# Node records gathered two tiles ahead and stored partition first, in a graph network's first table stage

### Which function is being tuned?

```python
k = typed_linear(x, ntype, Wk); q = typed_linear(x, ntype, Wq); v = typed_linear(x, ntype, Wv)   # by node type
kT = jnp.einsum('nhd,htdo->nhto', k, Watt)          # one K row and one V row for each node and edge type
vT = jnp.einsum('nhd,htdo->nhto', v, Wmsg)
a = jnp.einsum('ehd,ehd->eh', kT[src, :, etype], q[dst]) * pri[:, etype].T / SQRT_D
att = edge_softmax(a, dst, n)
hag = segment_sum((vT[src, :, etype] * att[:, :, None]).reshape(-1, 128), dst, n)
h = silu(typed_linear(hag, ntype, Wa)); h = h * alpha + x * (1 - alpha); h = layernorm(h) * g + b
# after two layers: out = layernorm(x + (h @ ff_w + ff_b))
```

### What was edited?

The gathers of a group's records are issued `NODES_AHEAD` = 2 tiles before the tile that takes them, where it was 1. The records are stored to `node_d` with the partition as the slow index, so that each partition's 49 records are one run of 1568 bytes, where it was 49 runs of 32 bytes. The gather's index follows: node n = 128 k + p lies at row 49 p + k, worked out by three small VectorE operations in the preparation into a new tile, `info_i`.

```diff
--- before.py
+++ after.py
@@ -72,6 +72,7 @@
 KEPT = 40
 FRING = 9
 XG = 4
+NODES_AHEAD = 2
 MID = ("skip", "gate", "edge", "const", "maxima", "first", "sel", "turn", "carry", "carried", "v", "ready", "exp", "across",
        "spread", "spreadc", "lo", "loT", "scan", "sums", "rest", "back", "used", "end", "rec", "store", "w", "blank")
 BIG = 1.0e30
@@ -139,6 +140,7 @@
     slow_r = sb(whole, "slow_r", [1, NCH + 2], I32)
     last_i = sb(whole, "last_i", [P, NG], I32)
     node_i = sb(whole, "node_i", [P, NS], I32)
+    info_i = sb(whole, "info_i", [P, NS], I32)
     piece_i = sb(whole, "piece_i", [P, NS, NPC], I32)
     qrow_i = sb(whole, "qrow_i", [P, NS], I32)
     part_i = sb(whole, "part_i", [P, NS], I32)
@@ -304,6 +306,8 @@
     count_g = sb(pre, "count_g", [NK, P])
     scan_g = sb(pre, "scan_g", [NK, P])
     tile_n = sb(pre, "tile_n", [NK, P])
+    high_n = sb(pre, "high_n", [P, NS], I32)
+    low_n = sb(pre, "low_n", [P, NS], I32)
     rank_ps = ps(pre, "rank_ps", [P, 512])
     turn_ps = ps(pre, "turn_ps", [P, 2, 512])
     count_ps = ps(pre, "count_ps", [NK, 512])
@@ -322,6 +326,7 @@
             "load", "rank", "rankp", "out", "fill", "ew", "w"))
         s_load2, s_ready, s_turn, s_turned, s_dve, s_pe, s_out2, s_span, s_fast, s_base, s_win = (prep_sem("p3_" + n) for n in (
             "load", "ready", "turn", "turned", "dve", "pe", "out", "span", "fast", "base", "win"))
+        s_halves = prep_sem("p3_halves")
 
         @block.gpsimd
         def _(pool):
@@ -525,6 +530,11 @@
             for q in range(NPC):
                 dve.tensor_scalar(piece_i[:, :, q], sorted_info[:, :, 0], float(NPC), float(q), ALU.mult, ALU.add)
             dve.tensor_copy(type_c[:], sorted_info[:, :, 1]).then_inc(s_sorted, 1)
+            dve.wait_ge(s_sorted, 1)
+            dve.tensor_scalar(high_n[:], node_i[:], P.bit_length() - 1, None, ALU.logical_shift_right)
+            dve.tensor_scalar(low_n[:], node_i[:], P - 1, None, ALU.bitwise_and).then_inc(s_halves, 1)
+            dve.wait_ge(s_halves, 1)
+            dve.scalar_tensor_tensor(info_i[:], low_n[:], float(NK), high_n[:], ALU.mult, ALU.add)
             dve.wait_ge(s_base, 64)
             dve.tensor_tensor(window_bf[:], rank_g[:], base_g[:].unsqueeze(2).broadcast_to([GT, NG, P]), ALU.subtract).then_inc(s_win, 1)
 
@@ -817,7 +827,7 @@
             def _(sp):
                 if not l:
                     sp.wait_ge(s_node, 1)
-                    sp.dma_start(node_d.rearrange("(k p) f -> p k f", p=P), info[:]).then_inc(s_rec, 16)
+                    sp.dma_start(node_d.rearrange("(p k) f -> p k f", p=P), info[:]).then_inc(s_rec, 16)
                     sp.wait_ge(s_rec, 16)
 
             @block.gpsimd
@@ -854,7 +864,7 @@
                         pool.wait_ge(s_row, g - 1)
                     for k in range(g * GP, (g + 1) * GP):
                         pool.indirect_dma_start(out=node_info[:, k, :], out_offset=None, in_=node_d,
-                                                in_offset=bass.IndirectOffsetOnAxis(ap=node_i[:, k:k + 1], axis=0),
+                                                in_offset=bass.IndirectOffsetOnAxis(ap=info_i[:, k:k + 1], axis=0),
                                                 bounds_check=NPAD - 1, oob_is_err=False).then_inc(s_inf[g % 2], 16)
 
                 def beside(n):
@@ -862,7 +872,7 @@
                     for k in range(EDGES_AT[n], EDGES_AT[n + 1]):
                         gather_edges(k)
                     for g in range(NGP):
-                        if n == ROWS_AT[g] - 1:
+                        if n == ROWS_AT[g] - NODES_AHEAD:
                             gather_nodes(g)
                         if n == ROWS_AT[g]:
                             scatter_kept_q(g)
```

### What did one profiled run look like?

One profiled execution on the slowest core, in us unless ns is written; L12 is line 12 of the kernel. 1 busy time (PEld: TensorE's weight loads), 2 busy tenths in 40 slices (PEclk: granted clock), 3 DMA queues, 4 the chain that ended last, 5 costly groups with the idle time before them and its releaser, 6 DMA issues. The chain is left out here.

```text
span 5631.4 us, 75141 instructions
## 1 busy us (share of the span) xinstructions
PE 3851.0 (68%) x19201; PEld 2860.3 (51%) x19202; DVE 3630.1 (64%) x6614; ACT 1617.0 (29%) x4029; POOL 3768.3 (67%) x3911
## 2 busy tenths in 40 slices
PE   1878856666666666666579996666666666666655
PEld 1323336655566555555433334555565655555544
DVE  3554457666666666666556666666666666666657
ACT  0544521111111111111266663111111111111137
POOL 5556447777777777777533335777777777777766
PEclk8888877777777777777688988777777777777766
DMA  8989966666667666666668996666667666666651
GB/s 131 367 352 367 377 237 188 191 193 191 191 190 191 195 191 191 192 191 190 170 282 367 377 384 204 191 191 190 191 190 191 191 190 191 190 192 191 191 144 39
DMA packets 411597, 1233.45 MB, mean 219 GB/s; under 512 B 169344, under 2 KB 222333, under 8 KB 360242
## 3 DMA queue, kind: packets, MB, share of 16 engines
q0 software_dynamic: 200944, 849.07, 46.4%
q1 hardware_dynamic: 121238, 148.25, 12.8%
q10 hardware_dynamic: 89300, 234.78, 11.0%
HBM read 573.24 MB, written 730.34 MB: 231 GB/s over the span
## 5 line engine op out<-in xcount | busy, mean ns | idle before, releaser
L1215 POOL DMA_INDIRECT kv_e<-table_d,row_s x1568 | 1484.3, 947 | 504.9 <-issue 482.7
L1215 POOL DMA_INDIRECT kv_e_<-table_d,row_s_ x1568 | 1483.9, 946 | 484.6 <-issue 477.3
L1460 PE MATMUL sum_ps<-pv,to_rank 128*128 128x136 f32 x3136 | 625.0, 380 | 132.3 <-DVE pv L1374 132.3
L1460 PE MATMUL sum_ps_<-pv_,to_rank_ 128*128 128x136 f32 x3136 | 622.7, 379 | 131.9 <-DVE pv_ L1374 131.9
L1460 PEld LDWEIGHTS sum_ps<-pv,to_rank 128*128 128x128 f32 x3136 | 593.3, 280 | 172.9 <-issue 167.2
L1460 PEld LDWEIGHTS sum_ps_<-pv_,to_rank_ 128*128 128x128 f32 x3136 | 592.5, 279 | 171.1 <-issue 164.6
L1426 PE MATMUL qe_ps<-q_w,of_rank 128*128 (+1 forms) x3168 | 515.5, 322 | 173.1 <-DVE kq_sel L1354 107.3
L1426 PE MATMUL qe_ps_<-q_w_,of_rank_ 128*128 (+1 forms) x3168 | 520.1, 324 | 151.4 <-DVE kq_sel L1354 79.9
L1426 PEld LDWEIGHTS qe_ps<-q_w,of_rank 128*128 128x128 f32 x3168 | 455.5, 226 | 227.1 <-issue 170.1
L1426 PEld LDWEIGHTS qe_ps_<-q_w_,of_rank_ 128*128 128x128 f32 x3168 | 460.2, 228 | 204.5 <-issue 179.8
L1354 DVE TENSOR_TENSOR kq_sel<-kv_e_,qe_ps_ 128x512 f32<-128x512 f32 x392 | 267.3, 682 | 282.8 <-DMA kv_e_<-table_d,row_s_ 282.4
(11 more groups left out here) (443 smaller groups left out, 6498.8 us busy)
## 6 DMA issues: line engine op xcount, KB each, us to landing
part_d<-arena ACTq DMA_DIRECT2D x203, 1088.0 KB, 4.7
local_b<-local_d SPq DMA_DIRECT2D x100, 512.0 KB, 5.9
local_b_<-local_d SPq DMA_DIRECT2D x100, 512.0 KB, 5.5
kv_e<-table_d,row_s POOLq DMA_INDIRECT x1568, 2.8
kv_e_<-table_d,row_s_ POOLq DMA_INDIRECT x1568, 2.8
q_w<-q_d SPq DMA_DIRECT2D x100, 64.0 KB
q_w_<-q_d SPq DMA_DIRECT2D x100, 64.0 KB
x_d<-h_sb SPq DMA_DIRECT2D x1, 3648.0 KB, 13.1
```

Of the source, the lines that this page charges most:

```text
L1215: pool.indirect_dma_start(out=kv_e[:, b, t, :], out_offset=None, in_=table_d, in_offset=bass.IndirectOffsetOnAxis(ap=row_s[:, b, t:t + 1], ...
L1460: last = pe.matmul(sum_ps[:, n % SB, (t - t0) * REC:(t - t0 + 1) * REC], to_rank[:, b, t, :], pv[:, b, t, :], start=True, stop=True)
```

### What were the times without the change?

| | |
|---|---|
| time, median of 3 (lowest to highest) | 5629.93 us (5626.48 to 5630.60) |
| span of the profiled execution | 5631.4 us |
| TensorE busy | 3851.0 us (68%) |
| VectorE busy | 3630.1 us (64%) |
| GpSimd busy | 3768.3 us (67%) |
| ScalarE busy | 1617.0 us (29%) |
| traffic | 1233.45 MB, mean 219 GB/s |

### Did it help?

The kernel now needs 0.53% less time.

The changed kernel took 5595.17 us (median of 4 runs, 5588.07 to 5598.62), the kernel before 5628.33 us in the same comparison: ratio 0.9947, 95% interval 0.9934 to 0.9959. By the ratio that is 30 us less (23 to 37); the two medians differ by 33 us. The profiled executions differ by 37.2 us, 5631.4 to 5594.2.

A forecast was written before the change was run, and what follows sets the result against it. The prediction took the DMA transfers to bound layer 0's edge-table stage; idle shares of 24 us and 7 us made at most 31 us, of which it took 24: 5606 us, between 5590 and 5622 in 8 cases of 10.

The forecast's parts named there:

- The main cause: Layer 0's edge table: VectorE's 79.0 us of waits for gathered records in 17 places leave transfers idle; a second tile covers nearly all.
- The sum: Layer 0's table stage, 340 to 700 us: idle shares of the transfers times length, at most 31 us to be had.
- 24 us for 400 to 700 us: Where the node gathers run: transfers rise from 0.90 to 0.98 busy over 300 us, worth 24 us.
- 7 us for the store's 60 us: Around the node store, 340 to 400 us: transfers rise from 0.86 to 0.98 busy, worth 7 us.
- The cut of 7 us: Table stage: of at most 31 us only 24 taken, as some waits remain and TensorE has little room to go faster.
- The lead: Node gathers: queued behind table pieces, with one tile of lead (10 to 11 us) they land about 4.6 us too late.
- the 10 us that the prediction put on it: Node gathers: a second tile of lead gives some 10 us more, covering nearly all the waits for records.
- Stall and loss: Table stage: VectorE's 79.0 us stall is not lost in full, since queued pieces keep moving; the loss is the idle share.
- The store: Node store: landed in 48.7 us as 6272 runs of 32 bytes; with 128 runs it should land before the first gather.
- The way to a slower kernel: Node store lands as late as before, GpSimd held some 21 us instead of 10.7: about 5640 us; slower by over 0.2%: 0.03.

### Why was the prediction right, and where its steps missed?

**The main cause held.** The forecast was that VectorE, held at the row casts until gathered records had landed, leaves the table's transfers idle, and that a second tile of lead ends this. It did: 79.0 us of such waits in 17 places became none, and the stage behind the node store became 37.1 us shorter. With the waits replayed on VectorE and all else as changed the kernel took 5622.41 us, a ratio of 0.9996 to the kernel before, so it is the standstill that cost the time. With the lead alone it took 5603.16 us (ratio 0.9967), with the store's new layout alone 5620.12 us (0.9994).

**The sum left out a stretch and was then cut.** Forecast were 24 us of gain; measured were 30 by the ratio (23 to 37), 33 between the medians and 37.1 in the traced stage. So 24 lies at the low edge of what the times allow, and the missing part is read from the traces. The prediction added up idle share times length and stopped at 700 us. Its terms were 24 us for 400 to 700 us and 7 us for the store's 60 us, at most 31 us. The stretch behind was left out, where a cast still waited 7.4 us for its records. The row of the kernel before, and the 40 us of the kernel after that lie as far from its stage's end:

```profile
700.00:740.00 40.00, 33.02 (x154) 11.98 (x147) 20.79 (x33) 21.07 (x47) 16.44 (x17) 0.87 0.82 340
659.30:699.30 40.00, 35.40 (x161) 13.14 (x162) 22.24 (x37) 22.54 (x52) 17.04 (x18) 0.95 0.93 382
```

The transfers (0.82 and 0.93 busy) run out near the end of the stage in both kernels, so this adds (0.93 - 0.82) x 40 = 4.4 us: 24.0 + 7.2 + 4.4 = 35.6 us, against 37.1 between the traces. The cut of 7 us, for waits that remain and for TensorE having little room, was not borne out: no wait remained, the transfers reached 0.98 from 400 to 700 us (0.94 around the store), and TensorE kept up at a granted clock of 0.90 where it had 0.81.

**The lead was misread.** The prediction took "one tile ahead" for 10 to 11 us and concluded that a gather lands some 4.6 us after that. In the trace the lead was next to nothing: from the end of a group's last gather issue to the moment when VectorE stood ready at the cast the median is 1.1 us (-11.1 to 4.4), because GpSimd comes late to the gathers. In the group shown it first issues the three query scatters of the group before, which wait for that group's cast, and the three gathers then take 3.7 us to issue. Timeline of before (start, us, engine, line; idle before):

```profile
435.59 0.98 POOL L838 DMA_INDIRECT q_d<-q_keep,qrow_i  x1 [1.15 <-DVE qrow_i L1039]
...
437.97 2.59 DVE L1004 COPY piece<-k_ps 128x512 f32<-128x512 f32 x4 [0.69 <-PE k_ps L993]
...
438.14 0.97 POOL L838 DMA_INDIRECT q_d<-q_keep,qrow_i  x1 [0.30 <-issue]
...
439.42 1.04 POOL L856 DMA_INDIRECT node_info<-node_d,node_i  x1 [0.30 <-issue]
440.76 1.00 POOL L856 DMA_INDIRECT node_info<-node_d,node_i  x1 [0.31 <-DVE piece L1004]
442.07 1.00 POOL L856 DMA_INDIRECT node_info<-node_d,node_i  x1 [0.30 <-ACT qkv_s L935]
...
446.66 0.37 DVE L1039 CAST qrow_i<-node_info 128x3 int32<-128x3 f32 x1 [6.10 <-DMA node_info<-node_d,node_i]
```

VectorE is ready at 440.56 us, when the first of three gathers has only been issued; they land 3.6 us after the last issue ends. The same group in the timeline of after:

```profile
408.25 1.02 POOL L866 DMA_INDIRECT node_info<-node_d,info_i  x1 [0.30 <-issue]
409.58 1.00 POOL L866 DMA_INDIRECT node_info<-node_d,info_i  x1 [0.31 <-issue]
410.88 1.00 POOL L866 DMA_INDIRECT node_info<-node_d,info_i  x1 [0.30 <-issue]
...
423.00 0.16 DVE L1049 CAST qrow_i<-node_info 128x3 int32<-128x3 f32 x1
```

Here 11.1 us pass; over the 19 groups the median is 11.9 (7.9 to 16.2). Before, a cast began at most 9.4 us after its last issue, which suggests that most groups would land in time with such a lead; after, all do. The records were thus late through their late issue rather than, as the prediction had it, through the queue of pieces behind a full tile of lead. The conclusion still came out right, because the second tile adds 10.8 us (between the medians) to whatever the first gave, close to the 10 us that the prediction put on it.

**Stall and loss.** That VectorE's waits are not lost in full, since queued pieces keep moving, held: 79.0 us of waits went with 37.1 us of stage, and 81 us of standstill put back cost 28.8.

**The store.** That it would land before the first gather wants it held: 9.8 us after its issue, while the first gather was issued 27.7 us after it. The way to a slower kernel, a store as late as before holding GpSimd 21 us, did not come about: stored in long runs the records landed within 9.7 to 10.0 us in all three traces that have that store. The new lead leans on this. With the lead alone GpSimd waited 3.9 us, as the store in short runs landed in 31.7 us in that trace; had it taken 48.7 us again, the wait would have been 3.9 + 17.0, some 21 us (an estimate from these figures).

### What carries over to other kernels?

A prefetch distance given in loop steps says little; read from the timeline how long lies between the end of the issue and the moment the consumer is ready, since the issuing engine may come to it late and several issues take their time. Price a stall by the idle share of what binds the stage, over all of the stretch where the stall occurs, and not by its own length; here 79.0 us of waits were worth 37.1 us of the traced stage. Where theories differ on whether a wait or what it waits for costs the time, replay the wait alone on its engine, and see which other engines it holds up there.

### What was not expected of the hardware?

The granted TensorE clock fell behind a standstill, and part of the transfers' idle time lay behind it, not in it. Windows of 5 us of the kernel before (columns: length, TensorE, its weight loads, VectorE, ScalarE, GpSimd, granted clock, DMA share, GB/s), around the first cast (at 399.9 us, after a wait of 12.4 us):

```profile
385.00:390.00 5.00, 4.37 (x20) 1.79 (x22) 2.46 (x4) 3.01 (x8) 0.00 (x0) 1.00 0.98 410
390.00:395.00 5.00, 0.75 (x4) 0.00 (x0) 0.00 (x0) 1.58 (x4) 0.09 (x1) 1.00 0.42 177
395.00:400.00 5.00, 0.00 (x0) 0.00 (x0) 0.07 (x1) 0.00 (x0) 3.95 (x4) 0.52 0.05 2
400.00:405.00 5.00, 4.25 (x13) 1.54 (x15) 2.58 (x5) 0.59 (x1) 3.91 (x4) 0.50 0.97 393
405.00:410.00 5.00, 5.00 (x15) 2.01 (x10) 2.67 (x4) 2.41 (x5) 3.78 (x5) 0.50 0.66 263
410.00:415.00 5.00, 5.00 (x25) 1.56 (x23) 2.26 (x5) 2.65 (x7) 3.78 (x5) 0.77 0.52 202
```

TensorE stood idle while VectorE did, came back at 0.50 of full speed (1.2 of 2.4 GHz), and was busy without a break from 405 to 415 us while the transfers were 0.66 and 0.52 busy. With the changed kernel and the waits replayed by clearing on VectorE the same shows behind the first of them, which ended at 394.0 us:

```profile
395.00:400.00 5.00, 5.00 (x17) 1.69 (x17) 2.24 (x4) 1.16 (x3) 3.88 (x4) 0.50 0.24 92
```

TensorE is busy throughout at half clock, and the transfers are 0.24 busy. How much of the 28.8 us that the replay cost in the stage is the standstill and how much the clock behind it was not separated.

In the same rows of the kernel before GpSimd, held from 384.2 to 394.9 us until the node store had landed, issues nothing. The transfers go on at first (0.98 busy from 385 to 390 us) and then run out (0.42, then 0.05). The Trainium skill, "DMA: Bandwidth & Descriptors", section Anatomy of one DMA, says that a DMA's semaphore wait is served on the issuing sequencer and not in the DMA engines; the trace agrees, as the table store that follows the gathers in GpSimd's program was issued only at 398.9 us, though VectorE and ScalarE had copied its half tile by 382.2 us.

The landing of the 6272 runs of 32 bytes was 48.7 us in one trace and 31.7 in another; that of the 128 runs of 1568 bytes was 9.8, 9.7 and 10.0 us in three. What the first depends on was not tried.
